# A state-space layer and mixture-of-experts kernel on eight cores: two gate products moved to GpSimd, the conditioning row spread by TensorE, x loaded first, and the second tile's output product ahead of the router

## Chip, cores and metric

One Trainium2 chip, all 8 cores, each running the same program on its own inputs without talking to the others. The metric is device microseconds of the slowest core for one execution. Engines are named as the profile names them: PE is TensorE, DVE is VectorE, ACT is ScalarE, POOL is GpSimd, SP is SyncE, which here only issues DMAs.

## What is computed

The input x has 4 batches of 512 rows of 512 numbers; c has one row of 512 for each batch. The reference, cut to its steps:

```python
mod = (silu(c) @ wmod).reshape(4, 6, 1, -1)
sa, ca, ga, sb, cb, gb = (mod[:, i] for i in range(6))
h = layernorm(x) * (1 + ca) + sa
proj = h @ in_proj_w.T                    # gate 8192 | conv channels 10240 | dt 128
xBC = silu(causal_conv4(proj_xBC) + conv_b)     # x 8192, B 8*128, C 8*128
y = ssd(x_heads, A, B, C, D, softplus(dt + dt_bias))   # 128 heads of 64
g = y * silu(gate)
g = g * rsqrt(mean(g * g over each of 8 groups) + eps) * norm_w
x = x + ga * (g @ out_w.T)
h = layernorm(x) * (1 + cb) + sb
w = top-2 of softmax(h @ W_router.T), renormalised, over 8 experts
x = x + gb * (h @ W_base.T + b_base + 2 * sum_e w_e * (h @ A_e.T) @ B_e.T)
```

## The kernel before

Two cores share a batch. Each computes 256 output rows of its own, as two tiles of 128 tokens, and carries in addition a prefix of 256 tokens whose state enters the recurrence. The 128 heads are 8 groups of 16. A **step** T = 0 to 15 is one group g = T // 2 and one of the two token tiles m = T % 2, in two halves h = 0, 1 of 8 heads each. Products that must be accurate are split: every fp32 operand becomes an fp16 high part (a copy on ACT, `split_hi`) and an fp16 remainder (a subtraction on DVE, `split_lo`), and `three` multiplies high by high, high by low and low by high.

There is no scheduler. Each engine has its own function with a hand-written list of calls: `lead()` for the start, `step(T)` for steps 0 to 13, `tail()` for steps 14 and 15 and the feed-forward part. Engines meet through counting semaphores (`wait_ge`). An engine runs its list strictly in order, so a waiting call holds up all that stand behind it.

**The start.** SP issues the four tiles of x (`xs`, tile name xall), then the first two of six 1 MB chunks of wmod (`load_wmod(0)`, `load_wmod(1)`, each as two DMAs of 512 KB, into tiles wo_hi and wo_lo), then `nw` and pieces of the projection weights (`raw`). ACT issues five loads of its own: c broadcast over 128 partitions (`silu_row`, tile yin), c as columns (`c_sb`), `small`, the dt weights (`wdt_raw`, tile sg) and the convolution table (`conv_c`). DVE runs the statistics of x (L1457), `x_norm` (L1468), then `dtw_low` (L1473), which needs the dt weights and ACT's copy of them, `dtw_high` (L1039), and then `mod_columns(0)` and `mod_columns(1)` (L1334): eight products of a wmod slice with silu(c), summed along the row. `mod_scale` (L1478, L1481) makes `mod_pre` of them. Only then do ACT and DVE scale the transposed x (L1049, L1487), and PE begins its first split product, `dt_product`. In DVE's list the three calls stand as

```python
                x_norm()
                dtw_low()
                mod_columns(0)
                mod_columns(1)
                mod_scale()
```

**The tail.** In steps 14 and 15 DVE does what POOL does in the other steps: `scores_rest` (L378, the low part of the score weights, s_lo) and `gate_product` (L385, g_sb times sg). The chain of one half is: DVE `weigh` (L1309) multiplies the decay with the scores, ACT `s_head` (L969) makes s_hi, DVE `scores_rest` makes s_lo, PE `intra` multiplies, DVE `y_all` (L1292) adds, the gate product follows, ACT `squares` (L933), POOL `rms` (L1787 to L1793), ACT `norm` (L939), PE `g_transposes` (L570), ACT and DVE split the result (`gT_head` L917, `gT_rest` L1263), PE `out_half` (L586 to L588). `split_lo` of the four last pieces of out_w, `LAST_O` (L371, wo_lo), stands in between.

**The feed-forward part** has the two token tiles i = 0, 1. Tile 0: DVE `mixed(0)`, `ffn_stats(0)`, `ffn_norm(0)`, PE `ffn_transposes(0)` (L761), ACT `ffn_columns(0)` (L1163), PE `ffn_router(0)` (L772), DVE `route(0)` (L1643 to L1656, thirteen small operations), PE `ffn_turn(0)` (L786), PE `ffn_base(0)` (L779) and `ffn_lora(0)` (L790). Tile 1 goes the same way once `out_half(15, 1)` has finished the output product and DVE has run `mixed(1)` (L1369, L1372), `ffn_stats(1)` and `ffn_norm(1)` (L1385).

## Time and profile before

| | |
|---|---|
| median of 3 runs | 619.66 us (619.08 to 620.73) |
| the profiled execution, its own time | 620.49 us |
| its span, slowest core (core 5) | 618.8 us; the eight cores 611.8 to 618.8 |
| busy, core 5 | PE 551.6 us (89%), DVE 539.2 (87%), ACT 505.3 (82%), POOL 346.0 (56%) |
| DMA | 83.72 MB, mean 135 GB/s |
| granted TensorE clock | 0.983 of full speed on core 5 |

The span runs from the first to the last instruction of a core; the execution's own time is 1.7 us longer. All times of rows are microseconds from the start of the span, except where a row says ns. The profile is of the slowest core, core 5, unless a row's group names another. Busy shares are averages over the whole span; the change touches the first 25 us and the last 60.

### The profile page before, as it was taken

Reading aid. Unit: us, or ns where it says so; the run is one execution under the profiler, and the core shown is the slowest. Engines: PE = TensorE matmul, PEld = TensorE weight load, DVE = VectorE, ACT = ScalarE, POOL = GpSimd, SP = SyncE. Lnnn points to the kernel's source line nnn. Section 1 sums busy time; section 2 is a strip of 40 time slices with the busy share of each in tenths; the row PEclk is TensorE's granted clock in tenths of the full one; section 3 lists DMA queues with packets and bytes.
Section 4 is the critical chain, followed back from the end, with each engine's and each line's share of the span. In section 5 each row is a group of like instructions: output and inputs, shape, how many; then the busy total and the mean of one; then the engine's idle time right before and its main releaser. Section 6 shows DMA issues by size and latency. Waiting matters only on the chain.

```text
span 618.8 us, 9603 instructions; the slowest of 8 cores (611.8 to 618.8 us)
## 1 busy us (share of the span) xinstructions
PE 551.6 (89%) x3204; PEld 289.7 (47%) x3204; DVE 539.2 (87%) x821; ACT 505.3 (82%) x887; POOL 346.0 (56%) x283
## 2 busy tenths in 40 slices
PE   0497869869999999999999999999999999989876
PEld 0233435435455555555455555554555455545443
DVE  2849986989989898989898989899998989878954
ACT  1487798778979897998989897989798979898821
POOL 1000328556585838583859386756856585868421
PEclk9998979989999999999999999999999999999889
DMA  8957456065343525352445344444344342139000
GB/s 171 289 175 210 117 144 187 34 183 208 119 138 107 177 79 179 109 176 97 138 171 169 104 137 160 146 137 133 131 138 144 106 167 78 60 71 261 29 1 34
DMA packets 24818, 83.72 MB, mean 135 GB/s; under 512 B 3137, under 2 KB 3777, under 8 KB 24642
## 3 DMA queue, kind: packets, MB, share of 16 engines
q1 hardware_dynamic: 23778, 82.25, 42.7%
q10 hardware_dynamic: 992, 0.86, 1.0%
q8 instruction: 26, 0.43, 0.3%
q14 instruction: 22, 0.18, 0.1%
HBM read 82.44 MB, written 0.66 MB: 134 GB/s over the span
## 4 chain that ended last, share of the span: by engine, by line
ACT 31%; DVE 24%; PE 20%; issue 15%; POOL 4%; DMA 3%; SPq 1%; ACTq 0%; DVEq 0%; POOLq 0%
ACT dec L952 9%; DVE z L1234 6%; DVE wo_lo L371 6%; PE bank L522 4%; PE bank L524 4%; PE bank L523 4%; ACT z L876 4%; ACT L960 3%; ACT wo_hi L858 2%; ACT z L891 2%; DMA wo_lo<-in_wmod 2%; ACT dec L960 2%; PE bank L618 2%; ACT wg_hi L858 2%; DVE yin L1272 2%
## 5 line engine op out<-in xcount | busy, mean ns | idle before, releaser
L1234 DVE SCALAR_TENSOR_TENSOR z<-bank,conv_c,z 128x511 f32<-128x511 f32 (+3 forms) x240 | 171.3, 715 | 28.0 <-ACT z L876 25.5
L522 PE MATMUL bank<-hT_hi,wx_hi 128*128 128x512 f16 (+1 forms) x320 | 119.2, 373 | 5.7 <-DVE z L1234 5.4
L523 PE MATMUL bank<-hT_lo,wx_hi 128*128 128x512 f16 (+1 forms) x320 | 118.9, 371 | 0.0
L524 PE MATMUL bank<-hT_hi,wx_lo 128*128 128x512 f16 (+1 forms) x320 | 118.7, 371 | 0.0
L378 POOL TENSOR_TENSOR s_lo<-dec,s_hi 128x1024 f16<-128x1024 f32 x28 | 59.9, 2140 | 99.2 <-ACT s_hi L969 99.2
L876 ACT ACTIVATE z<-bank,conv_c 128x512 f32<-128x512 f32 x80 | 60.0, 750 | 32.2 <-PE bank L524 32.2
L952 ACT ACTIVATE dec<-dec,cols 128x128 f32<-128x128 f32 x256 | 78.3, 391 | 0.0
L1743 POOL TENSOR_TENSOR xdt_lo<-xdt,xdt_hi 128x512 f16<-128x512 f32 x32 | 41.0, 1281 | 34.0 <-ACT xdt_hi L977 34.0
L371 DVE SCALAR_TENSOR_TENSOR wx_lo<-raw,wx_hi 128x1024 f16<-128x1024 f32 x40 | 54.2, 1357 | 0.7 <-ACT wx_hi L858 0.2
L1757 POOL TENSOR_TENSOR g_sb<-xall,dcol 128x512 f32<-128x512 f32 x32 | 54.4, 1700 | 0.0
L371 DVE SCALAR_TENSOR_TENSOR wo_lo<-raw,nw,wo_hi 128x512 f16<-128x512 f32 x64 | 53.2, 881 | 0.9 <-ACT wo_hi L858 0.9
L385 POOL TENSOR_TENSOR g_sb<-g_sb,sg 128x512 f32<-128x512 f32 x28 | 42.1, 1504 | 20.6 <-DVE g_sb L1292 20.6
L522 PE MATMUL bank<-wg_hi,hT_hi 128*128 128x512 f16 x128 | 49.2, 384 | 3.1 <-ACT sg L924 3.0
L522 PEld LDWEIGHTS bank<-hT_hi,wx_hi 128*128 128x128 f16 x320 | 31.5, 98 | 42.1 <-DVE z L1234 8.5
L550 PE MATMUL bank<-ident,z 128*128 128x128 f32 x256 | 38.6, 273 | 12.6 <-DVE xall L1254 8.9
L586 PE MATMUL bank<-wo_hi,gT_hi 128*128 128x512 f16 x128 | 49.5, 387 | 0.2 <-DVE gT_lo L1263 0.2
L587 PE MATMUL bank<-wo_lo,gT_hi 128*128 128x512 f16 x128 | 49.3, 385 | 0.0
L523 PE MATMUL bank<-wg_lo,hT_hi 128*128 128x512 f16 x128 | 49.3, 385 | 0.0
L524 PE MATMUL bank<-wg_hi,hT_lo 128*128 128x512 f16 x128 | 49.2, 384 | 0.0
L588 PE MATMUL bank<-wo_hi,gT_lo 128*128 128x512 f16 x128 | 49.0, 383 | 0.0
L1309 DVE TENSOR_TENSOR dec<-dec,sc 128x1024 f32<-128x1024 f32 x32 | 48.3, 1510 | 0.7 <-ACT dec L960 0.2
L524 PEld LDWEIGHTS bank<-hT_hi,wx_lo 128*128 128x128 f16 x320 | 31.5, 99 | 35.2 <-issue 1.4
(195 smaller groups left out, 1326.7 us busy)
## 6 DMA issues: line engine op xcount, KB each, us to landing
raw<-in_w SPq DMA_DIRECT2D x104, 512.0 KB, 4.7
dec<-cum_dram SPq DMA_DIRECT2D x32, 512.0 KB, 4.7
wo_hi<-in_wmod SPq DMA_DIRECT2D x6, 512.0 KB, 8.1
wo_lo<-in_wmod SPq DMA_DIRECT2D x6, 512.0 KB, 10.6
xall<-in_x SPq DMA_DIRECT2D x4, 256.0 KB, 10.0
wg_hi<-in_wb SPq DMA_DIRECT2D x1, 1024.0 KB, 9.5
z<-gate_dram SPq DMA_DIRECT2D x2, 256.0 KB, 14.2
z<-in_x SPq DMA_DIRECT2D x2, 256.0 KB, 14.2
```

Source lines behind the costliest of these rows:

```text
L371: ins = V.scalar_tensor_tensor(lo, r, scale, hi, op0=ALU.mult, op1=ALU.subtract)
L378: e.tensor_tensor(s_lo[:, h, :], dec_buf(T, h), s_hi[:, h, :], ALU.subtract).then_inc(slo_done, 1)
L522: mm(out_ap, ah, bh, start=(k == 0), stop=False)
L523: mm(out_ap, ah, bl, start=False, stop=False)
L524: last = mm(out_ap, al, bh, start=False, stop=(k == n_k - 1))
L586: mm(obank[:, :], gT_hi[:, k, :], wo_hi[:, k, :], start=(k == 0), stop=False)
L587: mm(obank[:, :], gT_hi[:, k, :], wo_lo[:, k, :], start=False, stop=False)
L588: r = mm(obank[:, :], gT_lo[:, k, :], wo_hi[:, k, :], start=False, stop=(k == XB - 1))
L876: A(z[:, n % NZ, 0:w], proj[pos % NPB][:, 0:w], ACT.Identity, bias=conv_b(g, j), scale=conv_w(g, j, 3)).then_inc(tap0_done, 1)
L952: r = A(dk, dk, ACT.Relu, bias=minus_cum[:, k:k + 1])
L1234: V.scalar_tensor_tensor(z[:, n % NZ, s:w], proj[pos % NPB][:, 0:w - s], conv_w(g, j, 3 - s), z[:, n % NZ, s:w], op0=ALU.mult, op1=ALU.add ...
L1757: G.tensor_tensor(half(g_sb[:, T % 2, :], h), half(main_x(T // MT, T % MT), h), heads(head_cols(dcol, T // MT, h), HP), ALU.mult).then_inc ...
```

## The change

Four things change, in the order written out by hand for each engine.

1. **c.** ACT no longer loads c into 128 partitions (256 KB written from one row of 2 KB); it loads the row once into one partition (`c_row`), PE multiplies it with a row of ones (`spread_c`, one 128x512 fp32 matmul into `sbank`), and ACT takes its silu from there. `silu_both` stands first in ACT's list. `dt_product`, which uses `sbank` too, waits for that silu.
2. **x's loads first.** The dt weights and the convolution table are issued by SP, behind both chunks of wmod, instead of by ACT; `nw` moves further back.
3. **Gate products.** The products (14, 1) and (15, 0) are computed by POOL. DVE's tail has a new order: `scores_rest(15, 1)` ahead of `y_inter(15, 1)`, `split_lo` of `LAST_O[0]` behind `y_all(15, 0)`. In ACT's tail the decay (15, 1) moves ahead of `s_head(15, 0)`, and `s_head(15, 1)` ahead of `norm(14)`.
4. **Second tile ahead of tile 0's router.** PE runs `out_half(15, 1)` before `ffn_router(0)`; DVE runs `mixed(1)`, `ffn_stats(1)` and `ffn_norm(1)` before `route(0)`.

```diff
@@ -213,6 +213,7 @@
 
         silu_row = yin[:, 0, :]
+        c_row = yin[0:1, 1, :]
         gate_tmp = [state[0:1, 1, i * CH:(i + 1) * CH] for i in range(2)]
 
@@ -253,8 +254,8 @@
             sem(n) for n in ("bn_done", "mv_done", "ve_done", "lnr_done", "xn_done", "lnT_done", "hhi_done", "hlo_done"))
         hf_done = [sem(f"hf_done{k}") for k in range(KT)]
-        dtw_step, dtps_done, dtp, scan_done, dlast_done, dtT_done, cols_done, dtc_done = (
-            sem(n) for n in ("dtw_step", "dtps_done", "dtp", "scan_done", "dlast_done", "dtT_done", "cols_done", "dtc_done"))
+        crow_done, dtw_step, dtps_done, dtp, scan_done, dlast_done, dtT_done, cols_done, dtc_done = (
+            sem(n) for n in ("crow_done", "dtw_step", "dtps_done", "dtp", "scan_done", "dlast_done", "dtT_done", "cols_done", "dtc_done"))
         cum_st, cdec_st, cdec_ld, gate_st, gate_step = (sem(n) for n in ("cum_st", "cdec_st", "cdec_ld", "gate_st", "gate_step"))
         conv_ready, nw_ready = sem("conv_ready"), sem("nw_ready")
@@ -457,11 +458,13 @@
                 load_wmod(0)
                 load_wmod(1)
-                sp.dma_start(nw64[:], nw_in).then_inc(nw_ld, 16)
+                sp.dma_start(wdt_raw, wdt_in).then_inc(wdt_ld, 16)
                 load_piece(PRO_PIECES[0])
+                sp.dma_start(conv_c[:], conv_in).then_inc(conv_ld, 16)
                 load_piece(PRO_PIECES[1])
                 load_wmod(2)
                 load_piece(PRO_PIECES[2])
+                sp.dma_start(nw64[:], nw_in).then_inc(nw_ld, 16)
                 load_piece(PRO_PIECES[3])
                 load_wmod(3)
@@ -694,6 +697,11 @@
                 r.then_inc(modps_done, 1)
 
+            def spread_c():
+                pe.wait_ge(const_ready, 5)
+                pe.wait_ge(cr_ld, 16)
+                mm(sbank[:, :], ones[0:1, 0:P], c_row, start=True, stop=True).then_inc(crow_done, 1)
+
             def ln_transposes(k):
                 if k == 0:
@@ -705,6 +713,7 @@
 
                 pe.wait_ge(dtw_step, 2)
+                pe.wait_ge(silu_step, 1)
                 three(sbank[:, :], lambda k: (dtw_hi[:, k, :], dtw_lo[:, k, :], hT_hi[:, k, :], hT_lo[:, k, :]), KT, hlo_done).then_inc(dtps_done, 1)
 
@@ -720,6 +729,7 @@
 
             def lead():
+                spread_c()
                 for k in range(KT):
                     ln_transposes(k)
@@ -818,8 +828,8 @@
                 out_half(NT - 1, 0)
                 ffn_transposes(0)
+                out_half(NT - 1, 1)
                 ffn_router(0)
-                out_half(NT - 1, 1)
                 ffn_base(0)
                 ffn_transposes(1)
@@ -1029,8 +1039,8 @@
                 decay(T + 1, 1)
             def silu_both():
-                act.wait_ge(cr_ld, 16)
-                A(silu_row, silu_row, ACT.Silu).then_inc(silu_step, 1)
+                act.wait_ge(crow_done, 1)
+                A(silu_row, sbank[:, :], ACT.Silu).then_inc(silu_step, 1)
                 act.wait_ge(c_ld, 16)
                 A(silu_c[:], c_sb[:], ACT.Silu).then_inc(silu_step, 1)
@@ -1080,9 +1090,9 @@
 
             def lead():
+                silu_both()
                 dtw_high()
                 dt_a()
-                silu_both()
                 h_full(0)
                 h_high(0)
@@ -1147,11 +1157,9 @@
                 s_head(0, 0)
 
-            act.dma_start(silu_row, cr_in.partition_broadcast(P)).then_inc(cr_ld, 16)
+            act.dma_start(c_row, cr_in.rearrange("(o d) -> o d", o=1)).then_inc(cr_ld, 16)
             act.dma_start(c_sb[:], c_in).then_inc(c_ld, 16)
             act.dma_start(small[:, 0:3], small_in).then_inc(small_ld, 16)
-            act.dma_start(wdt_raw, wdt_in).then_inc(wdt_ld, 16)
-            act.dma_start(conv_c[:], conv_in).then_inc(conv_ld, 16)
             lead()
             def exp_table():
@@ -1185,13 +1193,13 @@
                 squares(NT - 2, 0)
                 decay(NT - 1, 0)
+                decay(NT - 1, 1)
                 s_head(NT - 1, 0)
                 squares(NT - 2, 1)
-                decay(NT - 1, 1)
                 split_hi(LAST_O[0])
                 x_head(NT - 1, 1)
+                s_head(NT - 1, 1)
                 norm(NT - 2)
-                s_head(NT - 1, 1)
                 gate_silu(NT - 1, 0)
                 gT_head(NT - 2, 0)
@@ -1677,17 +1685,15 @@
                 y_all(NT - 2, 1)
                 tile_state(NG - 1, 1)
-                gate_product(dve, V, NT - 2, 1)
                 weigh(NT - 1, 0)
                 scores_rest(dve, V, NT - 1, 0)
...
                 weigh(NT - 1, 1)
                 y_inter(NT - 1, 0)
-                split_lo(dve, V, LAST_O[0])
+                scores_rest(dve, V, NT - 1, 1)
                 y_inter(NT - 1, 1)
                 y_all(NT - 1, 0)
-                scores_rest(dve, V, NT - 1, 1)
-                gate_product(dve, V, NT - 1, 0)
+                split_lo(dve, V, LAST_O[0])
                 gT_rest(NT - 2, 0)
                 split_lo(dve, V, LAST_O[1])
@@ -1702,10 +1708,10 @@
                 ffn_stats(0)
                 ffn_norm(0)
-                route(0)
                 mixed(1)
                 ffn_stats(1)
                 ffn_norm(1)
+                route(0)
                 route(1)
                 ffn_out(0)
@@ -1858,12 +1864,14 @@
                 x_dt(NT - 1, 1)
                 x_rest(NT - 1, 0)
+                gate_product(pool, G, NT - 2, 1)
                 x_times_D(NT - 1, 0)
                 x_times_D(NT - 1, 1)
...
                 x_rest(NT - 1, 1)
                 y_sum(NT - 1, 1)
+                gate_product(pool, G, NT - 1, 0)
                 rms(NT - 1)
                 bias_gate()
                 ffn_rstd(0)
```

How the instructions stand on the engines at three places. The names in the rows: xall is x, wo_hi and wo_lo hold the wmod chunks 0 and 1, sg the dt weights, raw a piece of the projection weights, yin the row of c; dec is the decay, s_lo and s_hi the split scores, g_sb the gated output.

SP's DMAs at the start, before:

```order
L418 DMA xall<-in_x 128x512 x4
L414 DMA wo_hi<-in_wmod 128x1024 x2
L414 DMA wo_lo<-in_wmod 128x1024 x2
L460 DMA nw<-in_nw 128x64
L394 DMA raw<-in_w 128x1024 x2
```

and now:

```order
L419 DMA xall<-in_x 128x512 x4
L415 DMA wo_hi<-in_wmod 128x1024 x2
L415 DMA wo_lo<-in_wmod 128x1024 x2
L461 DMA sg<-in_wdt 128x512
L395 DMA raw<-in_w 128x1024
L463 DMA conv_c<-in_conv 128x400
```

The load of sg has come from ACT's queue, where it was issued fourth, to a place behind 1 MB of x and 2 MB of wmod. DVE's list in the same stretch did not move; it still reads, with the new line numbers:

```order
L1476 TENSOR_SCALAR xall<-xall,mv,lnr 128x512 x4
L1481 SCALAR_TENSOR_TENSOR s_lo<-sg,s_hi 128x512
L1342 SCALAR_TENSOR_TENSOR wo_hi,mod_sb<-wo_hi,yin 128x512 x4
L1342 SCALAR_TENSOR_TENSOR wo_lo,mod_sb<-wo_lo,yin 128x512 x4
L1486 TENSOR_SCALAR mod_sb<-mod_sb 128x4
L1489 TENSOR_SCALAR mod_pre<-mod_sb,small 128x8
```

The operation on sg stands ahead of all eight products with wmod, as before.

DVE in the tail, from the state of the last group to the first gT_lo of step 14, before:

```order
L1285 TENSOR_TENSOR state<-state,bank 128x512
L385 TENSOR_TENSOR g_sb<-g_sb,sg 128x512
L1309 TENSOR_TENSOR dec<-dec,sc 128x1024
L378 TENSOR_TENSOR s_lo<-dec,s_hi 128x1024
L1320 SCALAR_TENSOR_TENSOR acc<-bank,acc 128x512
L1309 TENSOR_TENSOR dec<-dec,sc 128x1024
L1272 TENSOR_TENSOR yin<-bank,cols 128x512
L371 SCALAR_TENSOR_TENSOR wo_lo<-raw,nw,wo_hi 128x512 x2
L1272 TENSOR_TENSOR yin<-bank,cols 128x512
L1292 SCALAR_TENSOR_TENSOR g_sb<-bank,g_sb 128x512
L378 TENSOR_TENSOR s_lo<-dec,s_hi 128x1024
L385 TENSOR_TENSOR g_sb<-g_sb,sg 128x512
```

and now:

```order
L1293 TENSOR_TENSOR state<-state,bank 128x512
L1317 TENSOR_TENSOR dec<-dec,sc 128x1024
L379 TENSOR_TENSOR s_lo<-dec,s_hi 128x1024
L1328 SCALAR_TENSOR_TENSOR acc<-bank,acc 128x512
L1317 TENSOR_TENSOR dec<-dec,sc 128x1024
L1280 TENSOR_TENSOR yin<-bank,cols 128x512
L379 TENSOR_TENSOR s_lo<-dec,s_hi 128x1024
L1280 TENSOR_TENSOR yin<-bank,cols 128x512
L1300 SCALAR_TENSOR_TENSOR g_sb<-bank,g_sb 128x512
L372 SCALAR_TENSOR_TENSOR wo_lo<-raw,nw,wo_hi 128x512 x2
L1271 TENSOR_TENSOR gT_lo<-bank,gT_hi 128x512
```

Two gate products (g_sb<-g_sb,sg) have left DVE, and the second s_lo has moved ahead of the split of wo_lo.

DVE in the feed-forward part, now, from tile 0's normalised rows on; before, the row of max (then L1643) and all of tile 0's route stood directly behind the first row:

```order
L1393 TENSOR_SCALAR xall<-xall,mv,lnr 128x512
L1377 SCALAR_TENSOR_TENSOR xall<-bank,z 128x512
L1380 TENSOR_TENSOR xall<-xall 128x512
L1385 BN_STATS bn<-xall 128x6
L1387 BN_AGGR mv<-bn 128x2
L1389 TENSOR_SCALAR ve<-mv 128x1
L1393 TENSOR_SCALAR xall<-xall,mv,lnr 128x512
L1651 MAX rt<-bank 128x8
```

Tile 1's mixing, statistics and norm now stand ahead of tile 0's route.

## Rows read from the trace of the kernel before

**Rows 1.** Span of core 1: us from first to last instruction, mean granted clock.
```profile
core 1: 614.4 us, clock 0.988
```
**Rows 2.** Chain that ended last, core 5, to 25 us: start, us, what.
```profile
8.55 14.34 DMA wo_lo<-in_wmod
...
24.46 0.24 DVE mod_pre L1481
```
**Rows 3.** Timeline, core 5, start: start, us, engine, line, operation, idle before.
```profile
13.84 0.63 ACT L1039 ACTIVATE s_hi<-sg 128x512 f16<-128x512 f32 x1 [6.90 <-DMA sg<-in_wdt]
...
18.23 0.68 DVE L1334 SCALAR_TENSOR_TENSOR wo_hi<-wo_hi,yin 128x512 f32<-128x512 f32 x1
...
22.91 0.69 DVE L1334 SCALAR_TENSOR_TENSOR wo_lo<-wo_lo,yin 128x512 f32<-128x512 f32 x1 [0.92 <-DMA wo_lo<-in_wmod]
```
**Rows 4.** DMA queues, core 5, 0 to 10 us (q1 SP, q10 ACT): packets, MB, engines' share.
```profile
q10 hardware_dynamic: 178, 0.26, 43.8%
q1 hardware_dynamic: 247, 0.47, 25.7%
```
**Rows 5.** DMA queues, core 5, 10 to 20 us.
```profile
DMA packets 1480, 3.17 MB, mean 317 GB/s; under 512 B 427, under 2 KB 555, under 8 KB 1480
...
q10 hardware_dynamic: 542, 0.47, 14.0%
```
**Rows 6.** DMA queues, core 7, 0 to 20 us, and its wmod loads to 10 us.
```profile
q10 hardware_dynamic: 720, 0.73, 16.9%
...
DMA to landing us min/median/max: 11.0/12.1/13.3
```
**Rows 7.** Timeline of DVE, core 1.
```profile
20.83 0.23 DVE L1481 TENSOR_SCALAR mod_pre<-mod_sb,small 128x8 f32<-128x8 f32 x1
```
**Rows 8.** Timeline of DVE in the tail, core 5.
```profile
564.59 1.67 DVE L385 TENSOR_TENSOR g_sb<-g_sb,sg 128x512 f32<-128x512 f32 x1
566.18 2.06 DVE L1309 TENSOR_TENSOR dec<-dec,sc 128x1024 f32<-128x1024 f32 x1
...
572.84 2.44 DVE L371 SCALAR_TENSOR_TENSOR wo_lo<-raw,nw,wo_hi 128x512 f16<-128x512 f32 x2
...
576.40 2.20 DVE L378 TENSOR_TENSOR s_lo<-dec,s_hi 128x1024 f16<-128x1024 f32 x1
578.52 0.68 DVE L385 TENSOR_TENSOR g_sb<-g_sb,sg 128x512 f32<-128x512 f32 x1
```
**Rows 9.** Timeline of ACT in the tail, core 5.
```profile
564.69 1.06 ACT L960 ACTIVATE dec<-dec 128x1024 f32<-128x1024 f32 x1
...
572.88 1.14 ACT L939 ACTIVATE g_sb<-g_sb,rstd 128x1024 f32<-128x1024 f32 x1
573.92 1.04 ACT L969 ACTIVATE s_hi<-dec 128x1024 f16<-128x1024 f32 x1
```
**Rows 10.** The page's costliest groups: POOL's gate products: count, busy, mean ns, idle before.
```profile
L385 POOL TENSOR_TENSOR g_sb<-g_sb,sg 128x512 f32<-128x512 f32 x28 | 42.1, 1504 | 20.6 <-DVE g_sb L1292 20.6
```
**Rows 11.** Timeline of PE in the feed-forward part, core 5.
```profile
595.51 0.66 PE L761 MATMUL bank<-ident,xall 128*128 128x128 f32 x4 [1.04 <-DVE xall L1385]
...
607.47 1.46 PE L772 MATMUL bank<-wg_lo,xall 128*128 128x136 f32 x8 [0.54 <-ACT xall L1163]
```
**Rows 12.** The same product of tile 1 with the router's weights, PE, core 7.
```profile
600.47 1.46 PE L772 MATMUL bank<-wg_lo,xall 128*128 128x136 f32 x8 [0.53 <-ACT xall L1163]
```
**Rows 13.** A stretch, core 5: us, busy (x count) of PE, PEld, DVE, ACT, POOL, PEclk, DMA share, GB/s.
```profile
597.30:600.60 3.30, 3.30 (x11) 1.86 (x11) 1.59 (x10) 0.72 (x4) 0.00 (x0) 0.50 0.02 5
```
**Rows 14.** Timeline of DVE in the feed-forward part, core 5.
```profile
598.73 0.17 DVE L1643 MAX8 rt<-bank 128x8 f32<-128x8 f32 x1 [3.28 <-PE bank L772]
...
601.66 0.29 DVE L1656 TENSOR_TENSOR BT<-bank,rt 128x128 f32<-128x128 f32 x1
602.35 0.69 DVE L1369 SCALAR_TENSOR_TENSOR xall<-bank,z 128x512 f32<-128x512 f32 x1 [0.40 <-PE bank L588]
...
605.56 0.55 DVE L1385 TENSOR_SCALAR xall<-xall,mv,lnr 128x512 f32<-128x512 f32 x1 [0.66 <-POOL lnr L1841]
```

## The prediction

> **What bounds the kernel now.** I read the spans of the cores first, because the time is that of the slowest, then the chain that ended last, then the timelines of the two places that the change touches, and the DMA queues behind the first of them. The chain starts in DMAs: on core 5 the second half of the second wmod chunk is issued at 8.55 and lands at 22.89, and DVE finishes `mod_pre` right behind it [rows 2]. The reader is to see there that nothing before `mod_pre` matters except what delays it: ACT and DVE scale the transposed x only from it, and PE's first split product waits for them. So the start is worth what `mod_pre` moves. It stands at 24.46 on core 5 with a span of 618.8 (table), and at 20.83 on core 1 with a span of 614.4 [rows 1, 7]. The rest of the two runs is alike, 594.3 and 593.6, so the slowest core of this execution is the one whose start was latest. In the tail the chain runs through DVE without a gap from 572.84 to the last gate product, and in the feed-forward part through PE and DVE in turn. In between, the change touches nothing.
>
> The sum is made against the profiled execution, 620.49 us, which is 1.7 more than its span and 0.8 above the median of the runs shown, 619.66.
>
> **The start.** Removed: c's load into 128 partitions. ACT's queue moved 0.26 MB in the first 10 us, nearly all of it c, and held 43.8% of the 16 engines' time for it, 4.4 us, where SP's queue moved 0.47 MB in 25.7% [rows 4]. It is a slow transfer, and all that shares the engines waits for it. Added: a 2 KB load, one matmul, a silu read from the bank; they lie beside x's loads and statistics and cost nothing as long as the dt weights land later than about 8 us. x lands sooner too, which costs and gives nothing: what `x_norm` gains, `dtw_low` behind it waits away.
>
> For `dtw_low` is the catch. The dt weights used to land at 13.8, when ACT starts on them [rows 3]. Now they stand behind both wmod chunks on SP's queue, and DVE's list has `dtw_low` ahead of all eight wmod products. Before, those products ran while the last wmod half was still coming, and waited 0.92 for it [rows 3]; now none starts until all wmod and the dt weights are there. Call T the landing of the dt weights. Behind it come ACT's copy, 0.63, `dtw_low`, 0.60, some 0.08 of handing over, and what stood between the first product and `mod_pre`, 24.46 - 18.23 - 0.92 = 5.3 [rows 2, 3]: `mod_pre` is at T + 6.6. On core 5 it gains only if T is below 17.9, on core 1 below 14.2.
>
> T itself is not in the trace and is bounded. From below: x, wmod and the dt weights are 3.4 MB; at 317 GB/s, the mean of 10 to 20 us [rows 5], that is 10.7 us from the first issue at 0.8, so 11.5. From above: if nothing got faster, the last wmod half's 22.9. For a value I take that landing and subtract what no longer stands ahead: on core 5 22.89 - 4.4 for c - 1.4 for the rest of ACT's queue (14.0% of 10 us [rows 5]) + 0.8 for the dt weights' own 0.26 MB = 17.9. On core 7, whose last wmod half was issued at 5.6 and landed 13.3 later, ACT's queue held 16.9% of 20 us, 3.4 [rows 6]: 18.9 - 3.4 + 0.8 = 16.3. Nothing differs between cores once c's load is gone, so I take 17.2 for all, the middle of the two. Then `mod_pre` comes at 23.8 everywhere: 0.7 sooner on core 5, 3.0 later on core 1. Core 1 then spans 593.6 + 23.8 = 617.4 and core 5 618.1.
>
> ACT has one table load fewer ahead of the dt path; PE's own chain of projection products sets when ACT goes on there, so it counts nothing. The convolution table and `nw` are needed long after they land even from their new places.
>
> **The gate products.** (14, 1) took DVE 1.67 [rows 8], but the next call, `weigh(15, 0)`, needs the exponential that ACT ends at 565.75 [rows 9]. DVE can start it at 565.8 instead of 566.18: 0.4 gained, not 1.67. (15, 0) took 0.6 from 578.52 [rows 8]. Against it, `scores_rest(15, 1)` now stands where `split_lo` filled the wait for s_hi. ACT makes s_hi 1.05 sooner because `norm(14)` goes behind it, so from 572.9 to 573.95 [rows 9], and DVE stands idle for 1.1 from 572.84. Then all but the gate product follows, in 6.3 as before: the first gT_rest ends about 0.5 later than the old 579.7, and the 0.4 gained above cancels it. I take 0. POOL's products, 1.50 each [rows 10], end near 567.2 and 579.5, ahead of their readers. What is uncertain is who slows whom. DVE's `scores_rest` took 2.20 and the split pair 2.44 while POOL was at work [rows 8]; if POOL's new times spare them, DVE gains up to 1.1, and if POOL catches both and the last splits as well, it loses as much. Those are the ends.
>
> **The second tile ahead.** Now `out_half(15, 1)` starts when the transposes end, 596.17 [rows 11]. Its twelve products take 2.6 us at full clock. `mixed(1)` to `ffn_norm(1)` took DVE 3.76, 602.35 to 606.11, and a route 3.22, 598.73 to 601.95 [rows 14]. DVE now runs them in a row: 596.17 + 2.6 + 0.15 + 3.76 + 3.22 + 0.1 = 606.0 for `ffn_turn(0)`, which PE has ahead of tile 1's router product. That product can start at 606.2 instead of 607.47 [rows 11], 1.2 sooner. But about 1.0 of this is the clock: core 5 was granted 0.50 from 597.3 to 600.6 [rows 13], the lower level, and ran the first five products of `out_half` in it. Core 7 had the full clock there and started the same product at 600.47 [rows 12]; the same chain gives 600.2 on it, 0.3 sooner. So the new order gives 0.3 on most cores. The bound is now tile 0's route, not the output product.
>
> **Sum.** Core 5: -0.7 + 0 - 1.2 = -1.9, span 616.9. Core 1: +3.0 + 0 - 0.3, span 617.1. The slowest core is now one that was not, and the time is 617.1 + 1.7 = **618.8 us**, 0.9 below the median shown. A difference under 0.3%, 1.9 us, cannot be told from none here.
>
> **Rivals.**
> *The loads land early.* Should T be 16 or less on every core, the slowest spans 593.6 + 6.6 - 0.3 + T, 615.9, and the time is 617.6 or less; at T = 14.5, 616.1. For it: c's load may have slowed more than its own share. Against it: core 5's row, 17.9. The Trainium skill (DMA: Bandwidth & Descriptors, on arbitration and ordering) says that each of the 16 engines goes round the queues and takes the descriptors of one ring in order. By that rule T cannot lie ahead of the wmod data, as it did on ACT's ring; the trace of before agrees so far, with 13.8 for the dt weights and 22.9 for the last of wmod. Chance 0.27, with the smaller gains of the other parts in it.
> *The dt weights become the bound outright.* If the queue drains no faster than it did behind c, T is 20 or more, DVE idles from `x_norm` to 21, and the slowest core spans 619.9 or more: 621.6 us at T = 20, 623.9 at 22.3. It decides from T = 19.9 on. For it: x was slow from the first packets, and all eight cores now ask for their 3 MB at once. Against it: 4.4 us of engine time do vanish. Chance 0.11.
> *GpSimd and VectorE in each other's way.* DVE's operations of the tail run at the durations above whenever POOL is at work, and POOL now has 3 us more. That costs up to 1.1, and the time is 619.9. The Trainium skill (GPSIMD Engine Reference, its table of the engine) says that POOL shares its SBUF interface with VectorE, and names contention with instructions of two SBUF inputs; the split pair and `scores_rest` are such, and by that rule this change pays back on DVE part of what it takes off. The trace agrees, with a gate product of 0.68 and one of 1.67 [rows 8]. Chance 0.15, within 0.3% nearly always.
> *The forecast itself,* gains and losses that cancel: 0.47.
>
> **The numbers.** Faster by over 0.3% (below 617.8): 0.27. Within: 0.57, the forecast with most of the contention case. Slower by over 0.3% (above 621.5): 0.16, the dt weights' 0.11 and 0.05 for a lower clock in the wait that PE now has before `ffn_turn(0)`. The range takes T from 14.8 to 20.2: 616.4 to 621.8.
>
> **What would show it.** DVE idle between `x_norm` and `dtw_low`, some 5 us, released by ACT's copy or by DMA; the dt weights landing at 16 to 18.5; `mod_pre` at 23 to 25 on all cores and closer together; no wait for wmod. In the tail an idle of about 1 us before the second s_lo. At the end PE waiting for DVE's route before `ffn_turn(0)`. I am wrong if `mod_pre` stays below 22 on all cores, if DVE waits elsewhere in the first 25 us, or if the tail from the last step on shortens by over 1.5 on a core whose clock stayed full.

## The result and the profile after

| | before | after |
|---|---|---|
| median of 5 runs | 619.83 us (619.08 to 620.73) | 622.88 us (622.35 to 623.60) |
| the profiled execution, its own time | 620.49 | 623.60 |
| its span, slowest core | 618.8 (core 5) | 621.9 (core 6) |
| mean span of the eight cores | 614.7 | 619.4 |

The ratio is 1.0048 with an interval of 1.0032 to 1.0064: slower by 3.05 us, by more than 0.3%. In some executions, of any kernel, the cores of one die show a lower granted clock and the time is some per cent longer; they are left out of every number, which is why some of the experiments have only one or two executions and no ratio.

The spans and granted clocks of the cores after:

```profile
core 0: 616.7 us, clock 0.975
core 1: 620.3 us, clock 0.974
...
core 5: 618.3 us, clock 0.986
core 6: 621.9 us, clock 0.974
core 7: 617.6 us, clock 0.983
```

Core 1 spanned 614.4 before [rows 1] and core 5 618.8. The slowest core moved by 3.1, the mean of the cores by 4.7: before, core 5 stood 4 us above the mean, and now the slowest, core 6, stands 2.5 above it.

**The start.** The timeline of core 6, ACT and DVE (columns as in rows 3; `dtw_low` is L1481 now, the wmod products L1342, `mod_pre` L1489):

```profile
17.82 0.63 ACT L1049 ACTIVATE s_hi<-sg 128x512 f16<-128x512 f32 x1 [12.77 <-DMA sg<-in_wdt]
18.56 0.69 DVE L1481 SCALAR_TENSOR_TENSOR s_lo<-sg,s_hi 128x512 f16<-128x512 f32 x1 [6.21 <-ACT s_hi L1049]
19.17 0.68 DVE L1342 SCALAR_TENSOR_TENSOR wo_hi<-wo_hi,yin 128x512 f32<-128x512 f32 x1
...
24.39 0.23 DVE L1489 TENSOR_SCALAR mod_pre<-mod_sb,small 128x8 f32<-128x8 f32 x1
```

ACT starts on the dt weights at 17.82, against 13.84 before [rows 3]. DVE stands idle for 6.21 before `dtw_low`, and then runs all eight products without a wait. Over the eight cores ACT starts on them at 16.05 to 17.82, right behind their landing, and `mod_pre` is at 22.62 to 24.39, 23.55 on the mean, where it was 21.97 (20.39 to 24.46) before.

**The tail.** DVE on core 6 (`weigh` L1317, `scores_rest` L379, split pair L372):

```profile
565.62 2.25 DVE L1317 TENSOR_TENSOR dec<-dec,sc 128x1024 f32<-128x1024 f32 x1 [1.10 <-ACT dec L970]
...
568.99 1.86 DVE L379 TENSOR_TENSOR s_lo<-dec,s_hi 128x1024 f16<-128x1024 f32 x1 [1.12 <-ACT s_hi L979]
...
573.71 1.98 DVE L379 TENSOR_TENSOR s_lo<-dec,s_hi 128x1024 f16<-128x1024 f32 x1 [0.52 <-ACT s_hi L979]
...
576.81 3.35 DVE L372 SCALAR_TENSOR_TENSOR wo_lo<-raw,nw,wo_hi 128x512 f16<-128x512 f32 x2
```

And POOL on core 6 (L386 is the gate product, L1769 the addition ahead of it):

```profile
565.51 1.28 POOL L386 TENSOR_TENSOR g_sb<-g_sb,sg 128x512 f32<-128x512 f32 x1
...
576.67 1.27 POOL L1769 TENSOR_TENSOR g_sb<-g_sb,yin 128x512 f32<-128x512 f32 x1
577.90 1.71 POOL L386 TENSOR_TENSOR g_sb<-g_sb,sg 128x512 f32<-128x512 f32 x1
```

`weigh(15, 0)` took 2.06 in rows 8 and takes 2.25, the second `scores_rest` gained 0.2 (1.98 for 2.20), and the split pair, 2.44 in rows 8, takes 3.35: for 2.8 of the 3.35 it lies beside POOL's addition and POOL's new gate product. From DVE's `y_inter(14, 0)` to the first gT_lo of step 14 it is 27.69 on every core, and was 26.57 before on those at full clock.

**The feed-forward part.** PE on core 6:

```profile
599.54 1.09 PE L782 MATMUL bank<-wg_lo,xall 128*128 128x136 f32 x8
...
607.78 0.47 PE L796 MATMUL bank<-ident,BT 128*128 128x128 f32 x1 [3.28 <-DVE BT L1664]
608.05 2.02 PE L782 MATMUL bank<-wg_lo,xall 128*128 128x136 f32 x8
609.86 5.59 PE L789 MATMUL bank<-wg_hi,xall 128*128 128x512 f32 x8
```

DVE and POOL beside it, core 6 (L1652 is the second operation of a route, L1664 its last; L1852 is `ffn_bias(1)`):

```profile
603.42 0.17 DVE L1651 MAX8 rt<-bank 128x8 f32<-128x8 f32 x1
603.62 1.32 DVE L1652 TENSOR_SCALAR rt<-rt 128x8 f32<-128x8 f32 x1
603.65 1.27 POOL L1852 TENSOR_TENSOR xall<-xall,wg_lo 128x512 f32<-128x512 f32 x1 [0.73 <-DVE xall L1393]
...
607.43 0.29 DVE L1664 TENSOR_TENSOR BT<-bank,rt 128x128 f32<-128x128 f32 x1
...
610.32 0.23 DVE L1652 TENSOR_SCALAR rt<-rt 128x8 f32<-128x8 f32 x1
```

And stretches of core 6 (columns as in rows 13):

```profile
603.80:607.10 3.30, 0.70 (x5) 0.36 (x3) 2.98 (x11) 1.69 (x6) 1.11 (x1) 0.99 0.00 0
607.10:610.40 3.30, 2.62 (x10) 2.42 (x11) 0.82 (x5) 0.00 (x0) 0.00 (x0) 0.50 0.00 0
610.40:613.80 3.40, 3.40 (x5) 1.35 (x4) 2.55 (x13) 0.47 (x3) 0.00 (x0) 0.50 0.00 0
```

The reader is to see two things. An operation on 8 numbers per partition takes 1.32 where POOL is at work and 0.23 where it is not, and ends with POOL's, at 604.9. And PE, idle for 3.28 before `ffn_turn(0)`, is granted 0.50, the level of 1.2 GHz, from 607.04 on, 0.7 before the wait ends: tile 1's router product takes 2.02 for 1.09, its base product 5.59 for the 3.60 of tile 0. All eight cores have the 1.32 and a wait of 3.3, and on all eight a stretch at the lower level begins between 603.8 and 609.1, which is 1.0 ahead of tile 1's router product to 1.2 behind its start. Before, two cores had one in the feed-forward part or just ahead of it: core 5 [rows 13] and core 4, at 603.8.

**By stages.** Means over the eight cores of the profiled executions, us. The columns: when `mod_pre` starts; from there to DVE's `y_inter(14, 0)`; on to the first gT_lo of step 14; from the end of tile 0's ffn_norm to tile 1's router product; from that to the last product of the adapters; the mean span. "Tail" is the third. In brackets is the lowest of the eight. For the tail, and to router 1, that is a core with no stretch at the lower level there; behind router 1 all eight cores of after have one, the lowest too.

| kernel | mod_pre | middle | tail | to router 1 | to the end | span |
|---|---|---|---|---|---|---|
| before | 21.97 | 526.94 | 26.60 | 11.21 (11.08) | 7.56 (7.35) | 614.7 |
| after | 23.55 | 527.30 | 27.69 | 11.66 (11.54) | 8.70 (8.21) | 619.4 |
| e1_dtw_low_late | 18.24 | 527.77 | 28.06 (27.68) | 11.58 | 8.93 | 615.0 |
| e2_dt_weights_first | 19.34 | 527.20 | 27.92 (27.69) | 11.62 | 8.76 | 615.3 |
| e3_old_tail | 24.04 | 527.22 | 27.02 (26.57) | 11.68 | 8.35 | 618.7 |
| e4_old_ffn | 23.63 | 527.21 | 28.11 | 11.38 (11.09) | 7.56 | 618.3 |
| e5_bias_late | 18.12 | 527.61 | 27.71 | 10.54 (10.45) | 7.63 | 612.1 |
| e6_filled_wait | 17.95 | 527.65 | 27.70 | 11.60 | 6.99 (6.99) | 612.3 |
| e7_turn_behind_base | 18.03 | 527.71 | 27.96 (27.69) | 9.51 | 8.09 | 611.6 |
| e8_products_alone | 18.32 | 527.29 | 26.39 | 11.71 | 7.83 | 612.5 |
| e9_best | 17.93 | 527.39 | 26.80 (26.56) | 9.42 | 8.09 | 610.0 |
| e10_c_row_alone | 19.29 | 526.64 | 26.70 | 11.15 | 7.35 | 611.4 |
| e11_order_alone | 17.75 | 527.91 | 27.33 (26.86) | 11.64 | 8.53 | 613.5 |
| e12_best_bias_late | 17.83 | 527.53 | 26.71 (26.57) | 8.79 | 8.09 | 609.3 |

Between the tail and the end of ffn_norm lie two stretches, 5.17 to the last gate product (5.59 in e8 alone) and 11.2 to 11.35 from there. From the rows before and after, the 4.7 us on the mean core are 1.6 in the start, 0.4 in the middle, 1.1 in the tail, 0.45 to tile 1's router product and 1.1 behind it, with 0.1 in between.

### The profile page after: what moved, and what is told of

Its sections match the earlier page's. It is cut to its first block, busy times and chain, and to the rows that moved or that the text cites. A ratio compares the mean times of both kernels' runs of the same rounds, so it can differ in the third digit from the quotient of the medians.

```text
span 621.9 us, 9607 instructions; the slowest of 8 cores (616.7 to 621.9 us)
## 1 busy us (share of the span) xinstructions
PE 552.1 (89%) x3206; PEld 289.7 (47%) x3206; DVE 539.4 (87%) x819; ACT 503.1 (81%) x886; POOL 348.9 (56%) x285
## 4 chain that ended last, share of the span: by engine, by line
ACT 32%; DVE 25%; PE 20%; issue 15%; POOL 4%; DMA 3%; SPq 1%; ACTq 0%; DVEq 0%; POOLq 0%
ACT dec L962 8%; DVE z L1242 6%; DVE wo_lo L372 6%; PE bank L525 4%; PE bank L527 4%; PE bank L526 4%; ACT z L886 4%; ACT L970 3%; ACT wo_hi L868 3%; ACT z L901 2%; ACT dec L970 2%; DMA sg<-in_wdt 2%; PE bank L621 2%; DVE yin L1280 2%; ACT wg_hi L868 2%
## 5 line engine op out<-in xcount | busy, mean ns | idle before, releaser
L379 POOL TENSOR_TENSOR s_lo<-dec,s_hi 128x1024 f16<-128x1024 f32 x28 | 59.9, 2141 | 100.1 <-ACT s_hi L979 100.1
L386 POOL TENSOR_TENSOR g_sb<-g_sb,sg 128x512 f32<-128x512 f32 x30 | 45.0, 1502 | 20.6 <-DVE g_sb L1300 20.6
L372 DVE SCALAR_TENSOR_TENSOR wo_lo<-raw,nw,wo_hi 128x512 f16<-128x512 f32 x64 | 53.8, 891 | 1.6 <-ACT wo_hi L868 1.6
L372 DVE SCALAR_TENSOR_TENSOR wx_lo<-raw,wx_hi 128x1024 f16<-128x1024 f32 x40 | 54.2, 1357 | 0.7 <-ACT wx_hi L868 0.2
L1317 DVE TENSOR_TENSOR dec<-dec,sc 128x1024 f32<-128x1024 f32 x32 | 48.5, 1516 | 1.6 <-ACT dec L970 1.3
L526 PEld LDWEIGHTS bank<-hT_lo,wx_hi 128*128 128x128 f16 x320 | 31.5, 99 | 35.2 <-issue 8.3
```

What stands on the lines that cost most here:

```text
L372: ins = V.scalar_tensor_tensor(lo, r, scale, hi, op0=ALU.mult, op1=ALU.subtract)
L379: e.tensor_tensor(s_lo[:, h, :], dec_buf(T, h), s_hi[:, h, :], ALU.subtract).then_inc(slo_done, 1)
L526: mm(out_ap, ah, bl, start=False, stop=False)
```

## The experiments

Three groups each shared a chip and its executions of the kernel before: e1 to e4 (before 619.32 us there), e5 to e8 (619.85) and e9 to e12 (618.77). Ratios are to before on the same chip. Where two kernels of different groups are compared, the times stand beside each other as they are, and differences under 1 us are not read from them. "Mean of the cores" here is that of all executions counted: 615.0, 615.4 and 614.5 for before on the three, 619.3 for after.

**e1, the split of the dt weights later.** DVE's start:

```diff
-                dtw_low()
                 mod_columns(0)
                 mod_columns(1)
                 mod_scale()
                 h_full(1)
+                dtw_low()
```

Expected: 

> The changed kernel with one call moved on DVE: dtw_low, which waits for the dt weights, stands behind mod_scale and h_full(1) instead of ahead of the wmod products. Theory A (that one wait holds the eight products back): DVE goes from x_norm, which ends near 12.3, straight into them, mod_pre comes at 17.5 to 18.5 on every core instead of 22.6 to 24.4, and the time falls by 5 to 6 us, to about 617.3. Rival (the loads are the bound, and wmod lands hardly sooner than the dt weights): DVE waits for wmod instead, mod_pre stays above 21.5 and the time within 1.5 us of 622.9. A third possibility: mod_pre comes early but something behind it (the second and third wmod chunk, the weight pieces) takes the gain; then the time falls by less than the move of mod_pre.

Measured: 618.49 us, ratio 0.9985 (0.9965 to 1.0005), so no different from before. DVE on core 0:

```profile
12.15 0.69 DVE L1342 SCALAR_TENSOR_TENSOR wo_hi<-wo_hi,yin 128x512 f32<-128x512 f32 x1
...
16.10 0.69 DVE L1342 SCALAR_TENSOR_TENSOR wo_lo<-wo_lo,yin 128x512 f32<-128x512 f32 x1 [0.19 <-DMA wo_lo<-in_wmod]
...
17.65 0.23 DVE L1489 TENSOR_SCALAR mod_pre<-mod_sb,small 128x8 f32<-128x8 f32 x1
```

The products start behind `x_norm`, and `mod_pre` stands at 17.0 to 19.6, 5.3 sooner than after on the mean. The time fell by 4.4 against after, less than the 5 to 6 expected: in the profiled execution the middle, the tail and the end are 0.5, 0.4 and 0.2 longer than in after. So the place of one 0.69 us operation, behind a load that now lands last, cost the start 5.3: a gain of 3.7 against before became a loss of 1.6.

**e2, the load ahead of wmod instead.** SP's start:

```diff
+                sp.dma_start(wdt_raw, wdt_in).then_inc(wdt_ld, 16)
                 load_wmod(0)
                 load_wmod(1)
-                sp.dma_start(wdt_raw, wdt_in).then_inc(wdt_ld, 16)
```

Expected: 

> The changed kernel with the dt weights issued by SP ahead of the two wmod chunks instead of behind them. Theory A: they land at 8 to 10, dtw_low runs right behind x_norm, the wmod products from 13.0, mod_pre comes at 18.2 to 19, and the time falls by 4.5 to 5.5 us. wmod is delayed by 0.7 us, which shows only if its second half lands after 17. Rival (loads are the bound): as for the kernel with dtw_low moved, no more than 1.5 us.

Measured: 618.66 us, 0.9996 (0.9971 to 1.0021). `mod_pre` is at 18.3 to 20.3. The wait for `dtw_low` is gone on every core, and what is late next is wmod itself; DVE on core 1:

```profile
17.37 0.69 DVE L1342 SCALAR_TENSOR_TENSOR wo_lo<-wo_lo,yin 128x512 f32<-128x512 f32 x1 [1.00 <-DMA wo_lo<-in_wmod]
```

Order of the queue and order of DVE are thus two cures of one fault. The second is 1.1 better on the mean `mod_pre`, as it also takes `dtw_low` out of the way.

**e3, the tail of before** (its order on DVE and ACT, all four gate products on DVE), the rest as after:

```diff
                 tile_state(NG - 1, 1)
+                gate_product(dve, V, NT - 2, 1)
                 weigh(NT - 1, 0)
...
-                scores_rest(dve, V, NT - 1, 1)
+                split_lo(dve, V, LAST_O[0])
...
-                split_lo(dve, V, LAST_O[0])
+                scores_rest(dve, V, NT - 1, 1)
+                gate_product(dve, V, NT - 1, 0)
...
-                gate_product(pool, G, NT - 2, 1)
...
-                gate_product(pool, G, NT - 1, 0)
```

Expected: 

> The changed kernel with the tail of before: both gate products on DVE, and the order of before on DVE and ACT in steps 14 and 15. In the two traces the stretch from y_inter(14, 0) to the first gT_lo of step 14 is 26.6 us before and 27.7 after on every core. Theory B (the new order costs 1.1 there): the stretch is 26.6 again and the time 1.1 us lower. Rival (the stretch is longer for another reason, such as when the last pieces land): it stays near 27.7 and the time within 0.5 us.

Measured: 621.63 us, 1.0033 (1.0015 to 1.0050), 1.25 below after. The tail is 26.57 again on the cores at full clock, and the pair is short again; DVE on core 0:

```profile
572.18 2.43 DVE L372 SCALAR_TENSOR_TENSOR wo_lo<-raw,nw,wo_hi 128x512 f16<-128x512 f32 x2
```

So the gate products' move and its order cost 1.1.

**e4, the feed-forward order of before,** the rest as after:

```diff
                 ffn_transposes(0)
-                out_half(NT - 1, 1)
                 ffn_router(0)
+                out_half(NT - 1, 1)
...
+                route(0)
                 mixed(1)
                 ffn_stats(1)
                 ffn_norm(1)
-                route(0)
                 route(1)
```

Expected: 

> The changed kernel with the feed-forward order of before on PE and DVE: tile 0's router and route ahead of the second half of the output product. Theory C (the new order costs, by the longer route of tile 0 and by a lower clock behind PE's wait for it): from tile 0's normalised rows to tile 1's router product 11.1 us instead of 11.6, from there to the last lora product 7.4 instead of 8.2 to 9.9 with the clock at its upper level on most cores, and the time 1.5 to 2.5 us lower. Rival (the lower clock near 605 has to do with something earlier and comes back anyway): the time is 0.5 us lower at most.

Measured: 621.91 us, 1.0036 (1.0015 to 1.0056), 1.0 below after; 1.5 less on the mean of the cores. In the stages the theory holds: 11.09 on cores at full clock, and 7.56 on the mean again. In the time it comes out smaller than expected. The slowest core of the profiled execution, core 1 with a span of 622.1, had a stretch at the lower level ahead of the part that the edit touches (columns as in rows 13), and another from 610.15, behind tile 1's router product, without PE's wait:

```profile
593.40:596.70 3.30, 3.30 (x11) 1.73 (x12) 1.54 (x4) 0.60 (x1) 0.00 (x0) 0.53 0.00 0
```

Such stretches fall on one core or another, and the slowest core takes the time. What the order costs is better read off the next three.

The next kernels all stand on e1, so that the start is out of the way.

**e5, POOL's bias addition behind tile 0's route:**

```diff
                 pool.wait_ge(fxn_done, i + 1)
+                if i == 1:
+                    pool.wait_ge(fhw_done, 1)
```

Expected: 

> The kernel with dtw_low moved, and in it POOL's ffn_bias(1) held back until DVE has finished tile 0's route. In the changed kernel the route takes 4.22 us instead of 3.22, because its second operation takes 1.32 instead of 0.23 while POOL runs ffn_bias(1). Theory D (the two engines exclude each other there): the second operation takes 0.23 again, the route 3.2, the stretch from tile 0's normalised rows to tile 1's router product falls from 11.65 to 10.6 us on cores at full clock, and the time by about 1 us against the kernel with dtw_low moved, to 617.6. Rival (the operation waits for ACT or a semaphore): nothing changes, within 0.2 us in the trace.

Measured: 616.03 us, 0.9946 (0.9928 to 0.9965), 2.5 below e1, where about 1 was expected. DVE on core 0:

```profile
598.53 0.17 DVE L1651 MAX8 rt<-bank 128x8 f32<-128x8 f32 x1
598.74 0.23 DVE L1652 TENSOR_SCALAR rt<-rt 128x8 f32<-128x8 f32 x1
...
601.46 0.29 DVE L1664 TENSOR_TENSOR BT<-bank,rt 128x128 f32<-128x128 f32 x1
```

And PE on core 0:

```profile
601.81 0.33 PE L796 MATMUL bank<-ident,BT 128*128 128x128 f32 x1 [2.19 <-DVE BT L1664]
```

The operation is back at 0.23 on all eight cores, the route at 3.2, PE's wait at 2.2, and tile 1's router product comes 10.5 behind tile 0's norm, 0.6 sooner than before. The lower level shows there on three cores of eight, and the stretch behind that product is 1.3 shorter than in e1. So POOL's addition cost 1.1 directly. That the 1.3 of the clock is due to the shorter wait is likely but rests on one profile.

**e6, PE's wait filled** with 13 products whose result nobody reads; all of the reference is still computed:

```diff
                 ffn_transposes(1)
+                pe.wait_ge(yall_done, 2 * NT)
+                for _ in range(13):
+                    mm(ybank[:, :], gT_hi[:, 0, :], wo_hi[:, 0, :], start=True, stop=True)
                 ffn_turn(0)
```

Expected: 

> The kernel with dtw_low moved, and in it 13 matmuls 128x512 whose result nothing reads, put on PE between ffn_transposes(1) and ffn_turn(0), where PE waits 3.3 us for the route of tile 0. They take 2.8 us at full clock. Theory E (the wait is what lets the clock fall behind it): on most cores the clock stays at its upper level until the end, the stretch from tile 1's router product to the end of the last lora product is 7.4 us instead of 8.2 to 9.9, and the time falls by about 1 us. Rival (the clock falls for the work before, or the chip's load): the lower stretch near 600 to 610 is still there on most cores and the time within 0.5 us.

Measured: 616.93 us, 0.9952 (0.9936 to 0.9968), 1.6 below e1. PE on core 0:

```profile
597.01 2.97 PE L837 MATMUL bank<-wo_hi,gT_hi 128*128 128x512 f16 x13
600.46 0.33 PE L796 MATMUL bank<-ident,BT 128*128 128x128 f32 x1 [0.47 <-DVE BT L1667]
600.62 1.10 PE L782 MATMUL bank<-wg_lo,xall 128*128 128x136 f32 x8
601.56 3.60 PE L789 MATMUL bank<-wg_hi,xall 128*128 128x512 f32 x8
```

And a stretch of core 0:

```profile
600.40:604.00 3.60, 3.54 (x15) 2.25 (x16) 1.93 (x12) 0.47 (x3) 0.00 (x0) 1.00 0.00 0
```

The route is as slow as in after and the stretch up to it as long, 11.60, but what follows is 6.99 on every core, where it was 8.93 in e1. Nothing but what PE does in the wait differs. So 1.9 of e1's 8.93 and 1.7 of after's 8.70 are the clock's, and without them the new order would have that stretch 0.36 shorter than it was before on cores at full clock.

The wait makes the lower level far more frequent, but not certain. In after and e1 all eight cores have it behind the wait of 3.28. In e2, e3, e8 and e11, with the same wait, it is seven, six, four and eight: 41 cores of 48 in all. In the seven kernels with no such wait it is two of 56, core 4 of before and core 1 of e4. Core 0 of e8 kept the full clock behind it:

```profile
602.16 0.33 PE L796 MATMUL bank<-ident,BT 128*128 128x128 f32 x1 [3.27 <-DVE BT L1664]
602.33 1.10 PE L782 MATMUL bank<-wg_lo,xall 128*128 128x136 f32 x8
```

What else decides it stays open.

**e7, tile 1's products ahead of tile 0's turn** on PE:

```diff
                 ffn_transposes(1)
-                ffn_turn(0)
                 ffn_router(1)
                 ffn_base(1)
+                ffn_turn(0)
                 ffn_lora(0)
```

Expected: 

> The kernel with dtw_low moved, and in it PE runs tile 1's router and base products before ffn_turn(0), so that nothing on PE waits for tile 0's route. From tile 0's normalised rows to the end of the last lora product the changed kernel takes 20.0 us on its best cores and the kernel before 18.4. Theory F (the route of tile 0 ahead of tile 1's router product is what the new order costs): tile 1's router product starts 9.9 to 10.2 us after tile 0's rows instead of 11.65, the last lora product ends at 17.0 to 17.5, and the time falls by 2.5 to 3 us, to about 615.8. Rival (DVE's second route, which then ends later against PE, takes its place): 18.4, and 1.5 us in the time.

Measured: 615.86 us, 0.9942 (0.9925 to 0.9959), 2.6 below e1. PE on core 0:

```profile
602.60 1.46 PE L782 MATMUL bank<-wg_lo,xall 128*128 128x136 f32 x8 [1.27 <-ACT xall L1171]
603.89 3.60 PE L789 MATMUL bank<-wg_hi,xall 128*128 128x512 f32 x8
607.32 0.27 PE L796 MATMUL bank<-ident,BT 128*128 128x128 f32 x1
```

The wait of 3.3 has become one of 1.27 for ACT's columns, the route runs beside the products, no core has the lower level there, and from the norm to the end it is 17.6 where e1 has 20.5 and before 18.8. So once PE need not wait for the route, the new order of the tiles is worth 1.2 against before on the mean, and 1.0 between cores at full clock (17.45 for 18.43).

**e8, the gate products on POOL, in the order of before** on DVE, and on ACT, which is not shown:

```diff
-                scores_rest(dve, V, NT - 1, 1)
+                split_lo(dve, V, LAST_O[0])
...
-                split_lo(dve, V, LAST_O[0])
+                scores_rest(dve, V, NT - 1, 1)
```

Expected: 

> The kernel with dtw_low moved, and in it the tail with DVE's and ACT's order of before, while the products (14, 1) and (15, 0) stay on POOL. The stretch from y_inter(14, 0) to the first gT_lo of step 14 is 26.6 us with both on DVE in the old order and 27.7 with both on POOL in the new order. Theory B1 (the order costs, the products alone save what they took off DVE's path): 25.6 to 26.1, and 1.6 to 2.1 us less in the time. Rival B2 (POOL's added work slows DVE's operations by as much as it takes off them): 26.6 to 27.3, and 0.4 to 1.1 us less in the time.

Measured: two executions, 616.29 and 618.29, no ratio. The tail is 26.39, between what the two theories gave. DVE on core 0:

```profile
567.96 2.42 DVE L372 SCALAR_TENSOR_TENSOR wo_lo<-raw,nw,wo_hi 128x512 f16<-128x512 f32 x2
...
573.62 0.68 DVE L1271 TENSOR_TENSOR gT_lo<-bank,gT_hi 128x512 f16<-128x512 f32 x1
574.22 3.14 DVE L372 SCALAR_TENSOR_TENSOR wo_lo<-raw,nw,wo_hi 128x512 f16<-128x512 f32 x4
```

The pair is 2.42, as before, since POOL's gate product now runs beside the end of s_lo, gT_lo and the first of the next four splits. Those take 3.14, where e3 and e11 have 2.73, and the next stretch is 0.4 longer. Up to the last gate product it is 31.98 against 31.77 in the old tail: on POOL the products give nothing even in the order of before.

**e9, the parts that gained put together:** e1, e7's order, e3's tail. Expected: 

> The parts that the runs so far favour, together: c spread by PE, dtw_low behind the wmod products on DVE, the tail's order and both products as before the change, tile 1's router and base products ahead of ffn_turn(0) on PE. Theory: the parts add, since each acts in its own stretch: mod_pre 17.5 to 19, the stretch from y_inter(14, 0) to the last gate product 31.8 us, from tile 0's rows to the last lora product 17.5, and 614.8 us, 1.1 below the kernel that has all but the tail. Rival (with a shorter tail another stretch of lower clock appears, or the end is set elsewhere): 615.5 or more.

Measured: two executions, 612.91 and 614.35, no ratio; mean span 609.9. From the norm to the last product it is 17.5, and from `y_inter(14, 0)` to the last gate product 31.74 on the cores at full clock: by the stages the parts add up.

**e10, c's row spread by TensorE alone,** on the kernel before:

```diff
-                act.dma_start(silu_row, cr_in.partition_broadcast(P))
+                act.dma_start(c_row, cr_in.rearrange("(o d) -> o d", o=1))
...
+                mm(sbank[:, :], ones[0:1, 0:P], c_row, start=True, stop=True).then_inc(crow_done, 1)
...
-                A(silu_row, silu_row, ACT.Silu)
+                A(silu_row, sbank[:, :], ACT.Silu)
```

Expected: 

> The kernel before with the spreading of c by PE alone; the dt weights and the convolution table stay on ACT's queue, and all else is as before. Theory (c's broadcast load held up all others): x's last tile lands near 8 instead of 9.8 to 13.5, mod_pre comes at 17.5 to 20 instead of 20.4 to 24.5, and the time falls by 2.5 to 4 us. Rival (the moved loads, not c's, freed the queue): mod_pre above 20 on most cores, and less than 1.5 us.

Measured: one execution, 615.41, no ratio; mean span 611.45, 3.1 below before's on that chip. ACT on core 0 starts on the dt weights at 10.02:

```profile
10.02 0.63 ACT L1047 ACTIVATE s_hi<-sg 128x512 f16<-128x512 f32 x1 [3.70 <-DMA sg<-in_wdt]
```

`mod_pre` is at 18.3 to 20.2, 2.7 sooner than before on the mean, though no other load moved. The edit also puts `silu_both` first in ACT's list; before, no product on DVE waited for it, so the gain is that of the loads: x's last tile lands at 8.4 to 9.8 for 9.7 to 13.5.

**e11, the tail's new order alone,** all gate products of steps 14 and 15 on DVE, POOL's two left out:

```diff
+                gate_product(dve, V, NT - 2, 1)
                 weigh(NT - 1, 0)
...
                 split_lo(dve, V, LAST_O[0])
+                gate_product(dve, V, NT - 1, 0)
```

Expected: 

> The kernel with dtw_low moved, and in it the tail's new order on DVE and ACT with all gate products back on DVE; it fills the fourth corner. From y_inter(14, 0) to the last gate product the corners so far are 31.8 us (old order, DVE), 32.0 (old order, POOL), 32.9 (new order, POOL). If order and place add: 32.7. If the new order suits the products on POOL: 33.3 or more. If POOL's products slow DVE in the new order more than in the old: 32.3 or less.

Measured: one execution, 617.94. DVE on core 0:

```profile
565.29 1.97 DVE L379 TENSOR_TENSOR s_lo<-dec,s_hi 128x1024 f16<-128x1024 f32 x1 [0.52 <-ACT s_hi L979]
...
568.39 2.34 DVE L372 SCALAR_TENSOR_TENSOR wo_lo<-raw,nw,wo_hi 128x512 f16<-128x512 f32 x2
```

With e3 and e8 this completes a square. From `y_inter(14, 0)` to the last gate product, cores at full clock (the third case of the expectation):

| | products on DVE | products on POOL |
|---|---|---|
| order of before | 31.77 | 31.98 |
| new order | 32.04 | 32.86 |

The order alone costs 0.27, the place alone 0.21, both 1.09. What is over, 0.6, is in the splits. Only with both does the pair lie beside POOL's addition and gate product, and it takes 3.35 instead of 2.34, 1.0 more; in the order of before the same product of POOL costs the next four splits 0.4. The rest of the place's effect is the same in both orders: 0.4 gained before `weigh`, 0.8 lost in it and in the first `scores_rest`, 0.6 gained for the product that DVE no longer makes.

**e12, e9 with e5's wait of POOL.** Expected: 

> The combined kernel and ffn_bias(1) held back behind tile 0's route as well. Theory (PE sets the end there, through tile 1's base product): no change from the combined kernel, 17.4 to 17.5 us from tile 0's rows to the last lora product. Rival (DVE's two routes set it): 0.5 to 1.0 less there and in the time.

Measured: 612.88 us, ratio 0.9920 (0.9892 to 0.9949), mean span 609.5. It is faster than before and than after; against e9, with its two executions, the time shows no difference. DVE on core 0:

```profile
595.59 0.23 DVE L1652 TENSOR_SCALAR rt<-rt 128x8 f32<-128x8 f32 x1
...
598.81 1.26 DVE L1652 TENSOR_SCALAR rt<-rt 128x8 f32<-128x8 f32 x1
```

POOL's addition now falls on the second operation of tile 1's route, which has time to spare. From the norm to the end it is 16.88 for 17.51, so the theory that PE sets that end by itself fell. What held it in e9 is seen on ACT, core 0 of e9 first:

```profile
596.30 0.21 ACT L1176 ACTIVATE rt<-rt 128x8 f32<-128x8 f32 x1 [6.32 <-DVE rt L1652]
...
596.51 1.49 ACT L1171 ACTIVATE xall<-bank,mod_sb 128x128 f32<-128x128 f32 x4
```

And of e12:

```profile
595.85 0.21 ACT L1176 ACTIVATE rt<-rt 128x8 f32<-128x8 f32 x1 [5.23 <-DVE rt L1652]
...
596.50 1.51 ACT L1171 ACTIVATE xall<-bank,mod_sb 128x128 f32<-128x128 f32 x4 [0.35 <-PE bank L771]
```

ACT has the exponential of tile 0's route ahead of tile 1's columns. In e9 it waits for the slowed L1652, and the columns, free since PE's transposes, behind it; in e12 the columns wait for the transposes alone. Core 0 of e12 runs 0.64 later as a whole at this point, so its columns come 0.65 sooner behind the norm.

## Why the prediction missed

The forecast was 618.8 with a range of 616.4 to 621.8, and the kernel takes 622.9, slower than before where no difference was thought likeliest.

**The start held.** T was forecast at 17.2 (the middle of the forecast's 17.9 and 16.3 is 17.1, which changes nothing) and came at 16.05 to 17.82; `mod_pre` was forecast at 23.8 on all cores and came at 22.6 to 24.4; DVE idled 4.3 to 6.2 for ACT's copy, and nothing waited for wmod. Core 1 went from 20.83 to 24.14, 3.3 for the forecast 3.0. The Trainium skill (DMA: Bandwidth & Descriptors, section Queues, rings and completion order) says that each engine consumes the descriptors of a ring in order; the trace agrees, with the dt weights landing 0.65 to 1.45 behind the last half of wmod on every core. The rival of an early landing, and that of T over 19.9, both fell. That c's load was expensive was right too: e10 shows 2.7 us of start for it alone, and e1 the 3.7 that the change would have had, had `dtw_low` not stood first. The forecast saw both the gain and the loss, and said that the slowest core would be one that was not the slowest before.

**The gate products were mis-sized: 0 was taken, 1.1 measured.** Step by step: `weigh` starts when the exponential ends, as said, but takes 2.25 for 2.06, and the first `scores_rest` 1.86 where e3 shows 1.22, so more than the 0.4 gained is lost again. The idle time before s_lo was 0.52, not 1.1. Two terms failed. The "0.4 gained" at the first product was a loss of 0.4. And "then all but the gate product follows, in 6.3 as before" kept the pair at 2.44 in a place where POOL had a new gate product to run, of 1.71; the pair took 3.35. The rival of contention named this pair and its limit of 1.1, and was right in kind and in size, with a chance of 0.15. The Trainium skill's rule (GPSIMD Engine Reference, section Specifications: the SBUF interfaces are shared with VectorE, with contention for its instructions of two SBUF inputs) spoke against the change, and the traces agree: two splits took 1.40 on core 6 with POOL idle, and 2.34, 2.43 and 3.35 in this place, by what POOL does meanwhile. e8 and e11 show that it takes both the place and the order.

**The second tile ahead was mis-sized: -0.3 was forecast, +1.6 measured,** in two terms. The first is "a route 3.22". In after it is 4.3, because `ffn_norm(1)` sets off `ffn_bias(1)` on POOL at the moment at which DVE, which has the route right behind the norm now, starts on it. e5 moves POOL's addition, and the route is 3.22 again. With it gone tile 1's router product comes 0.6 sooner than before, so the chain of the forecast held, and what it left out was the other engine. The second is the clock. The wait before `ffn_turn(0)` was named, and "0.05 for a lower clock in the wait" was all the chance it had; all eight cores went to the lower level behind it. e6 fills the wait and has it on none, so this is shown and not argued, though other kernels with the same wait kept the full clock on up to four cores. The forecast had read from rows 13 that core 5 lost 1.0 to the lower level and credited the change with that 1.0, without asking whether the change's own wait would bring the same back, on all cores.

**The sum.** The forecast had the slowest span at 617.1; it is 621.9. On core 6 the stages say: start 0.6 over the 23.8 forecast, tail 1.1, to tile 1's router product 0.55 more than on core 1 before where -0.3 was forecast, so 0.85, and from that product to the end of the span 13.8 for the 11.6 of core 1 before, 2.2 (its two products at the lower level took 2.9 more than at the upper, 2.02 + 5.59 for 1.10 + 3.60, and the rest 0.7 less). That is 4.75 for a miss of 4.8. The middle, where the change touches nothing, is 0.4 longer on the mean than before in after and 0.3 to 1.0 longer in the kernels built on it, but not in e10. Its cause stays open.

## What to carry to other kernels

When a load moves to the back of a queue, look for the first instruction in each engine's list that waits for it: it holds up all behind it, and moving that instruction was worth as much here as moving the load. Price an operation that is moved by what the neighbouring engine does at its new place, above all DVE beside POOL, even if it is a tiny one on a chain of tiny ones. A new wait of PE ahead of long fp32 products can cost twice, once as a wait and once in the clock, so give PE the other tile's products ahead of what it would wait for.
